# Moving eight sums of node features and bias on GpSimd behind the last tail addition in a four-layer graph network

**Trace summary.** The page is one execution under the profiler, slowest core; times in us unless marked ns, Lnnn a source line. Parts: engine busy times, 40 slices in busy tenths (PEclk is TensorE's granted clock), DMA queues, the critical chain, the costliest instruction groups (busy, mean ns, idle before and its releaser), DMA issues.

```text
span 1028.2 us, 17256 instructions
## 1 busy us (share of the span) xinstructions
PE 952.4 (93%) x4706; PEld 720.4 (70%) x4707; DVE 784.1 (76%) x1454; ACT 611.0 (59%) x950; POOL 406.2 (40%) x407
## 2 busy tenths in 40 slices
PE   5887996999999999999799999999989999998997
PEld 2445884776777777777575888888857777776886
DVE  7797754888999989988653977683368888898675
ACT  2475434888898999989514033243477767775410
POOL 1543004777777777777322312233000000072160
PEclk9897998999999999999989999999999999999999
DMA  7005236888888888888432000028653322204001
GB/s 287 2 1 218 105 120 184 281 268 288 290 269 259 263 263 259 265 258 260 141 132 102 1 1 1 1 103 327 205 162 84 83 63 62 62 1 164 1 31 51
DMA packets 62579, 152.12 MB, mean 148 GB/s; under 512 B 8240, under 2 KB 25392, under 8 KB 62256
## 3 DMA queue, kind: packets, MB, share of 16 engines
q1 hardware_dynamic: 41392, 82.08, 24.6%
q0 software_dynamic: 21120, 69.22, 21.5%
HBM read 130.30 MB, written 20.97 MB: 147 GB/s over the span
## 4 chain that ended last, share of the span: by engine, by line
PE 55%; POOL 20%; issue 9%; DVE 7%; DMA 4%; ACT 4%; ACTq 0%; DVEq 0%; SPq 0%; POOLq 0%; PEldq 0%
POOL arena L546 20%; PE ps L332 7%; PE ps L334 7%; PE ps L333 7%; PE ps L1123 6%; PE ps L1135 6%; PE ps L1156 5%; PE ps L1144 5%; DMA arena<-messages_dram,src_i 4%; DVE arena L1376 3%; PE ps L876 2%; PE ps L933 2%; PE ps L1234 1%; PE ps L1227 1%; PE ps L858 1%
## 5 line engine op out<-in xcount | busy, mean ns | idle before, releaser
L546 POOL DMA_INDIRECT arena<-messages_dram,src_i x264 | 253.0, 958 | 141.3 <-issue 136.7
L1527 DVE SCALAR_TENSOR_TENSOR msg_lo<-ps,msg_hi 128x1024 fp32r<-128x1024 f32 x132 | 161.5, 1223 | 8.6 <-ACT msg_hi L728 1.3
L719 ACT ACTIVATE ps<-arena 128x1024 f32<-128x1024 f32 x132 | 135.6, 1027 | 43.8 <-DMA arena<-messages_dram,src_i 30.4
L728 ACT ACTIVATE msg_hi<-ps 128x1024 fp32r<-128x1024 f32 x132 | 133.8, 1013 | 0.9 <-PE ps L981 0.9
L981 PE MATMUL ps<-w1e_hi,attr_hi 128*128 128x512 f32 x264 | 109.5, 415 | 19.0 <-ACT ps L719 16.4
L996 PE MATMUL ps<-msg_hi,oh_edge 128*128 128x512 f32 x264 | 104.7, 396 | 2.7 <-DVE msg_lo L1527 1.9
L981 PE MATMUL ps<-w1e_lo,attr_hi 128*128 128x512 f32 x264 | 104.2, 395 | 0.0
L981 PE MATMUL ps<-w1e_hi,attr_lo 128*128 128x512 f32 x264 | 104.1, 394 | 0.0
L996 PE MATMUL ps<-msg_lo,oh_edge 128*128 128x512 f32 x264 | 103.0, 390 | 0.0
L1644 DVE CUSTOM_DVE_ANT_0 arena<-ps,arena 128x1024 f32<-128x1024 f32 x64 | 78.1, 1221 | 25.3 <-PE ps L1135 18.7
L815 ACT ACTIVATE arena<-ps 128x512 f32<-128x512 f32 x128 | 69.6, 598 | 45.0 <-PE ps L1144 45.0
(11 more groups left out here) (305 smaller groups left out, 2001.3 us busy)
## 6 DMA issues: line engine op xcount, KB each, us to landing
arena<-in_attr_t_dram SPq DMA_DIRECT2D x132, 128.0 KB, 3.9
queries_keys_dram<-stage SPq DMA_DIRECT2D x16, 512.0 KB, 5.3
k_h<-queries_keys_dram SPq DMA_DIRECT2D x16, 512.0 KB, 6.8
arena<-messages_dram,src_i POOLq DMA_INDIRECT x264, 4.0
counts_dram<-arena SPq DMA_DIRECT2D x1, 4096.0 KB, 13.0
turned_counts_dram<-arena SPq DMA_DIRECT2D x8, 512.0 KB, 2.8
arena<-counts_dram SPq DMA_DIRECT2D x1, 4096.0 KB, 15.2
q_h<-queries_keys_dram SPq DMA_DIRECT2D x16, 256.0 KB, 5.2
```

Source lines behind the costliest of these rows:

```text
L546: pool.indirect_dma_start(out=gath[:, u, j * D:(j + 1) * D], out_offset=None, in_=p_dram, in_offset=bass.IndirectOffsetOnAxis(ap=src_i[:, ...
L719: act.activation(pair(u), gath[:, u % SLOTS, :], ACT.Copy).then_inc(seeded, 1)
L728: act.activation(msg_hi[:, u % PAIRS, :], pair(u), ACT.Relu).then_inc(hi_set, 1)
L1527: dve.scalar_tensor_tensor(msg_lo[:, u % PAIRS, :], pair(u), 0.0, msg_hi[:, u % PAIRS, :].bitcast(F32), ALU.max, ALU.subtract).then_inc(lo ...
```

**Starting point.**

| What | Value |
|---|---|
| Median of 3 runs | 1028.5 us (1025.94 to 1031.17) |
| The profiled execution's own time | 1029.98 us |
| Span of the profile | 1028.2 us, 17256 instructions |
| Mean granted TensorE clock | 0.975 of full speed |
| TensorE busy | 952.4 us (93%) |
| VectorE busy | 784.1 us (76%) |
| ScalarE busy | 611.0 us (59%) |
| GpSimd busy | 406.2 us (40%) |

**Task.**

```python
support = x @ weight
adj = jnp.zeros((n, n)).at[edge_index[0], edge_index[1]].set(1.0) + jnp.eye(n)
degree = adj.sum(axis=1, keepdims=True)
d_inv_sqrt = jnp.where(degree > 0, jax.lax.rsqrt(degree), 0.0)
out = (d_inv_sqrt * adj * d_inv_sqrt.T) @ support + bias
x = _layernorm(x + out)
```

**Patch.** The eight sums of node features and bias leave the loop over the tails and stand in a loop of their own behind it. VectorE's single wait for all eight of them is replaced by one wait for each block, ahead of the first use of that block.

```diff
                 pool.tensor_tensor(cnt[:, :, d], cnt[:, :, d], tails[:, b % 4, :, 0:wide_to], ALU.add).then_inc(tail_added, 1)
-                if b < NB:
-                    pool.tensor_tensor(xn[:, b, :], xn[:, b, :], b0_s, ALU.add).then_inc(xb_set, 1)
+
+            for b in range(NB):
+                pool.tensor_tensor(xn[:, b, :], xn[:, b, :], b0_s, ALU.add).then_inc(xb_set, 1)
...
-            dve.wait_ge(xb_set, NB)
             counts_turned(1)
             edge_tables()
...
                     if i >= 2:
                         dve.wait_ge(x_set, i - 1)
+                    dve.wait_ge(xb_set, i + 1)
                     dve.scalar_tensor_tensor(y_s[:, i % 2, :], ps[:, 2 + i % 2, :], dinv[:, i:i + 1], xn[:, i, :],
                                              ALU.mult, ALU.add).then_inc(y_set, 1)
```

**Estimate beforehand.** The prediction took VectorE and TensorE, not GpSimd, to bound the counting stage. A gain of 7 us less 2.5 us lost to the splits made 4.5 us faster: 1024.0 us, between 1020.0 and 1028.0.

**Outcome.** About level: a run takes 0.4% less time than it did.

| | Median | Ratio to before |
|---|---|---|
| Before, 9 runs | 1030.51 us (1025.94 to 1031.72) | |
| Changed, 9 runs | 1025.37 us (1023.0 to 1026.98) | 0.996, 95% interval 0.9947 to 0.9972 |

The kernel is faster by 0.4% by the ratio, or 4.1 us of 1028.5 us; the two medians of nine runs are 5.1 us apart. The spans of the two profiled executions are 1028.2 and 1024.5 us, 3.7 us apart.

The account below looks back on a forecast made before the run.

Parts of the forecast that it names:

- The gain: Counting stage, about 24 to 84 us: early rounds without the sums fall to about the later length, up to 8.3 us, taken as 7.
- The comparison of the three rounds: Counting stage: rounds from 30.66 to 59.26 us, with sums, take 9.5 us each; those to 79.56 us, tails alone, 6.8 us.
- strongest rival: Early rounds held by TensorE and its low clock, giving only 2 us; splits cost 5 us: 1031.5 us; no chance of its own.
- The loss behind the last tail: Before layer 0's first block: two to four of eight splits each wait for a sum, costing the path 2.5 us.
- the exclusion: Behind the last tail: VectorE operations of 130 elements take 1.24 us beside GpSimd's tensor_tensor of 1.27 us, so they exclude each other.
- the waits by block cost nothing: Layer 0: one wait per block costs nothing, as the sums end before the first block is done.
- The net: Whole kernel: 7 us gained less 2.5 us lost, or 4.5 us faster.

**Why the prediction was right: a gain of 8.2 us in counting, 3.6 us given back to the splits.**

The main cause: in the old place the eight sums of features and bias on GpSimd kept VectorE from writing its one-hot tiles, with which TensorE counts the edges, and VectorE set the pace there. Eleven one-hots took 10.37 us beside four sums, ten take 5.35 us without them. With the sums left out altogether (layer 0 then lacks its bias) the kernel took 1022.31 us, 0.9927 of before. With fills of zeros in their place, which keep GpSimd busy but read nothing, it took 1022.09 us, and ten one-hots took 5.36 us. GpSimd itself stood on the chain of waits of this stage only with its last tail, 0.5 us in both kernels. So it is the reading sum beside a VectorE instruction that counts, not GpSimd's occupation.

**The gain was forecast as up to 8.3 us, taken as 7 us; it was 8.2 us.** The last tail ends at 76.1 us in place of 84.3 us. The comparison of the three rounds with sums (10.9, 9.3 and 8.4 us, so 9.5 us only on average) to the three with only the tail additions of line 508 on GpSimd (6.8 us) gave the right number, since all six rounds now take 6.8 to 6.9 us on average. Cutting it to 7 us, for which the prediction gives no term, was the error. Its strongest rival feared that TensorE's low clock would hold the early rounds anyway; it was the other way round. The clock of 0.66 between 40 and 50 us went with one-hots that came slowly. With no sums among them it was 1.00, and the block of `x @ weight` there fell from 5.71 to 3.49 us.

**The loss behind the last tail was forecast as 2.5 us, by two to four splits of the supports (line 1424) that each wait for a sum; it was 3.6 us.** Three splits did wait, 1.71 us each in place of 0.70 us, about 3.0 us in sum. (The prediction read the exclusion from an operation of 130 elements that took 1.24 us beside GpSimd; no kernel here shows that one undisturbed, and the splits give the comparison.) Left out was what stands beside them: VectorE's addition of the diagonal to a block of counts, 1.16 us in place of 0.29 us, and two splits beside the casts of the message weight, which the sums had pushed back among them, 1.04 us each. These excesses sum to 4.6 us of VectorE's time. Not all of it reached the path: before, VectorE had waited 1.0 us for ScalarE between the same splits, and the second of the two slowed splits lies beside TensorE's last matmuls of the block, which set the pace from there. Another 0.3 us lies ahead of VectorE's part: TensorE's transposes started 2.1 us behind the last tail in place of 1.7 us, and no run shows why. TensorE's clock is no part of the loss, since those last matmuls ran at a granted clock of 0.50 in both kernels. With the sums moved on behind the last split all of these operations were back at their old length, and the kernel took 1022.97 us, 3.0 us less than with the sums directly behind the last tail (1025.96 us in the same job). Of these 3.0 us not all is the overlap, since TensorE's clock was higher there too; but up to the fourth split the time behind the last tail fell from 13.5 to 10.0 us, with 10.1 us before the change, and this part of it does not hang on the clock. With the sums left out it is 10.0 us as well. That shows that the loss lies in this overlap.

**That the waits by block cost nothing was right, and they bring nothing either.** With VectorE's one wait for all eight sums put back the kernel took 1025.96 us, 0.9967 of before (0.9955 to 0.998), against 0.996 (0.9947 to 0.9972) for the change.

**The net was forecast as 4.5 us; it was 4.1 us by the ratio and 5.1 us by the medians.** Both terms were too small, by 1.2 and 1.1 us, and these errors cancelled, so that the closeness of the net is luck in part; the mechanism of both was right. By the trace the first gather of the edge stage started 4.4 us sooner. The 0.7 us lost from there to the end is within what profiles of kernels with the same code there differ by: 863.1 to 865.8 us in six kernels.

The Trainium skill, "SBUF — State Buffer", section "Who interferes with whom", says that a VectorE instruction with two inputs in SBUF contends with a GpSimd instruction that reads SBUF and not with one that only writes it. This case's traces agree on both sides: one-hots of 0.94 us beside sums, 0.54 us beside fills, as with no sums at all. The same section says that `tensor_reduce` never contends on this chip; here the reduction of 1024 columns took 1.21 us in each kernel, beside GpSimd or not.

**What to carry to other kernels.**

Cost a GpSimd instruction off the path by what it stops: look at whether VectorE, where it sets the pace, runs instructions with two on-chip inputs beside it (two inputs are the case tested here; a normalisation with one took 1.13 us beside sums in place of 0.55 us), and compare a stretch with and without the overlap in the same trace. Before moving such work, look in the new place for the same exclusion, small operations and displaced GpSimd work included. Of eight sums that cost 8 us in one place, 3.6 us came back in another, and behind the last split less. A place where VectorE waits or reads PSUM may be better still: its addition of a block from PSUM took 0.75 us beside the sums and 0.74 us without. No kernel here was built for that.

**What the runs showed of the hardware.**

- An instruction that is kept out shows the wait as its own duration and not as idle time: splits of 0.70 us read 1.71 us beside sums and 1.04 us beside the casts of the message weight (0.57 us each undisturbed). In the table of idle time and releasers the loss is not seen.
- A GpSimd fill of 128x1024 fp32 took 0.95 us beside VectorE's one-hots and slowed none of them.
- TensorE's granted clock fell with VectorE's delay in the counting stage: 0.66 between 40 and 50 us with sums among the one-hots, 1.00 in the five kernels without.
- In the first block of layer 0 the clock did not simply follow the splits. The last ten matmuls ran at 0.50 with the splits held up, and also in the kernel before and with the sums left out, where the splits were undisturbed; with fills in the old place, and with the sums behind the last split, they ran at 1.00. Why is open.
